# Low half of Z's state made directly behind f*c of X, first input products put at the end of the pass before, small tables loaded last

## The chip, the cores and the metric

The kernel runs on all 8 cores of one Trainium2 chip, one program on each core with its own order of columns. The time is in device microseconds (us) of the slowest core. Of the kernel before there are three timed runs: 1510.67, 1511.68 and 1512.76 us, median 1511.68 us. PE is the matrix engine, DVE the vector engine, ACT the scalar engine, POOL GpSimd, and SP the engine that issues the loads.

## The reference, cut to what matters

```
h = tokens(x, W, b, cls) ++ txt                 # patches to 128 features, then 512 text rows; batch 2
h = h + lstm1(lstm0(layernorm(h)))              # lstm0: 256 units, lstm1: 128 units, over all rows in order
h = h + moe(layernorm(h)) + layernorm(h)        # 4 groups x 8 experts of 128 -> 512 -> 128, top-2 gates

step of an LSTM:
  z = x_t @ W + b + h @ U                       # four gates i, f, g, o
  c = sigmoid(f) * c + sigmoid(i) * tanh(g)
  h = sigmoid(o) * tanh(c)                      # a row that is all zero leaves h and c alone
```

## The kernel before

**How the LSTMs are tiled.** The sequence is cut into 28 pieces of L = 131 steps. With batch 2 they are NC = 56 columns, which every core computes side by side. A piece starts from a guessed state; after a pass over all 131 steps the end state of each piece is moved one piece on and the pass is repeated. `first_pass` is a rough start over the steps 57 to 130. `lstms` runs a second pass (`WARM[1]` = (0, 25, 91)) and then a loop of full passes until the start states no longer move; here that loop runs once. The 256 units of the first LSTM are two halves, X and Y; the second LSTM is Z, one step behind. In the second pass Z runs only from step 91, in the looped pass from step 0.

**How a number is held.** A state h is given to PE as two fp16 parts, high and low = h - high. `high` (L957) writes the high part, `whole` (L961) the fp32 state, and `low` (L966) the low part; `forget` (L933) is f*c, `admit` (L937) i*g, `cell` (L949) their sum. `finish_z` makes the low part of Z and copies seven columns of Z's state to `LAT` (L971).

**What sets the order.** Every engine runs its list in the order written and waits at semaphores. In an iteration PE makes the recurrent products of X and Y (`recur`, "hist,u" in the trace, 48 products when both parts are used), then the input products of the next step (`project`, "RHS,bw" and "XN,w", 32 products), then Z's input products (28, "RHS,bw" and "hist,w") and Z's recurrent products (12). The last ones wait for `high_ready[Z]` and `low_ready[Z]`. ACT makes the gates (`fioX` and so on, L861) and the tanh of the cell (L870), and DVE does the rest. Steps of the second pass below `exact` = 25 use one part only; they are called plain here.

**Between passes** PE, ACT and DVE meet: DVE moves the states (L1016 to L1032), waits for `pe_arrived` and `act_arrived`, clears the semaphores and releases both with `next_pass`.

**Loads beside the passes.** SP first loads 18 small tables of the last stage, waits for all of them, and then loads the expert weights in chunks of 512 KB into 4 slots. During the second pass `halves` gives each of the first 36 steps half a chunk, which ACT (L885) and DVE (L999) split into fp16 parts. ACT waits for the chunk (`chunk_in`) inside the step.

`mixture` is the last stage, the experts.

Of the kernel before, what the change touches and what calls it, by code (L numbers as in the profile page):

```python
# [43 lines left out]
WARM = ((57, NEVER, NEVER), (0, 25, 91))  # L44
# [546 lines left out]
def load_chunk(sp, stage, W1, W2, c):  # L591

    n = c // 2 * CH
    to = stage[:, c % SLOTS, :]
    if c % 2 == 0:
        src = W1.rearrange("g e d h -> d (g e) h")[:, n:n + CH, :]
        return sp.dma_start(to.rearrange("p (n h) -> p n h", n=CH), src)
    src = W2.rearrange("g e (c p) d -> p (g e) c d", p=P)[:, n:n + CH, :, :]
    return sp.dma_start(to.rearrange("p (n c d) -> p n c d", n=CH, d=P), src)
# [10 lines left out]
def lstms(nc, used, XN, state, hist, hist1, w0, u0, w1, u1, bw, bias, RHS, CNT, masked, first, L, own_states, experts, b2s, small):  # L610
# [24 lines left out]
    with ExitStack() as ctx:  # L635
# [95 lines left out]

        def halves(number, j):

            return [j] if number == SPLIT_PASS and j < 2 * FIRST_CHUNKS else []

        @block.sync
        def _(sp):
            sp.wait_ge(b2_zero, 1)
            for to, src in small:
                sp.dma_start(to, src).then_inc(small_in, 16)  # L740
            sp.wait_ge(small_in, 16 * len(small))
            for c in range(FIRST_CHUNKS + SLOTS):
                if c >= SLOTS:
                    sp.wait_ge(chunk_low, 2 * (c - SLOTS + 1))
                load_chunk(sp, stage, W1, W2, c).then_inc(chunk_in[c % SLOTS], 16)
            for k in range(SLOTS):
                sp.wait_ge(chunk_in[k], 16 * len(range(k, FIRST_CHUNKS + SLOTS, SLOTS)))

# [3 lines left out]

        @block.tensor
        def _(pe):
            pe.wait_ge(zeroed, 1)

            def product(out, weights, moving, start=False, stop=False):
                return pe.matmul(out, weights, moving, start=start, stop=stop, skip_group_check=True)  # L758
# [23 lines left out]
                        mm = product(z(c, j)[:, g, :], weights, moving, stop=(k != X and part == int(full)))  # L782
                return mm

            def one_pass(plain, a, exact, az, last=False):
                def wait(sem, n):
                    if n > 0:
                        pe.wait_ge(sem, n)

                for c in (X, Y):  # L790
                    project(c, a)
                for j, t in iterations(a, az):
                    if j is not None:
                        full = j >= exact
# [27 lines left out]
                    if t is not None:  # L822
                        project(Z, t)
                        wait(high_ready[Z], t - az)
                        wait(low_ready[Z], t - az)
                        recur(Z, t, Z, 0, True)
                        recur(Z, t, Z, 1, True).then_inc(input_ready[Z], 1)
                if last:

                    pe.wait_ge(nnear_done, 1)  # L830
                    pe.matmul(pN[0:1, 0:1], nnear[:, :], ones[:, :], start=True, stop=True).then_inc(summed, 1)
# [2 lines left out]
                pe.sem_inc(pe_resumed, 1)  # L834

            def all_passes(plain):
                for a, exact, az in WARM[1:]:
                    one_pass(plain, a, exact, az)
                with pe.While(lambda: pe.value_load(go[0:1, 0:1], min_val=0, max_val=1) != 0):
                    one_pass(plain, 0, 0, 0, last=True)  # L840

            with pe.If(pe.value_load(masked[0:1, 0:1], min_val=0, max_val=1) != 0):
                all_passes(plain=False)
# [63 lines left out]
        def _(dve):  # L907
# [10 lines left out]
            def one_pass(plain, number, a, exact, az, last, next_a, next_az):  # L918
# [48 lines left out]
                            .then_inc(low_ready[c], 1)  # L967

                def finish_z(t):
                    low(Z, t)  # L970
                    nc.vector.tensor_copy(own_states[:, t * OWN:(t + 1) * OWN], whole_h[Z][:, 0:OWN])  # L971

                for j, t in iterations(a, az):
# [3 lines left out]
                        whole(Z, t - 1)  # L977
                    if j is not None:
                        forget(X, j)
                        admit(X, j)  # L980
                        forget(Y, j)
                        cell(X, j)
                        admit(Y, j)
                        keep_o(X, j)
                        cell(Y, j)
                        keep_o(Y, j)
# [19 lines left out]
                if az < L:  # L1006
                    high(Z, L - 1)
                    whole(Z, L - 1)
                    finish_z(L - 1)


# [741 lines left out]
```

## Time and profile before

| | |
|---|---|
| median of the timed runs | 1511.68 us |
| profiled execution | 1516.83 us, span 1515.0 us on core 5, the slowest |
| spans of the other cores | 1501.0 to 1513.9 us |
| PE busy | 1283.7 us, 85% of the span |
| DVE busy | 1222.3 us, 81% |
| ACT busy | 1003.3 us, 66% |

Stages of core 5: `first_pass` up to about 215 us; second pass from there to 631 us, of which the plain steps go to 296 us, full steps of X and Y alone to 486 us, and steps with Z to the end; looped pass to about 1108 us; experts to 1515 us.

A row of the timeline gives the start and the length of a group of neighbouring instructions in us, the engine, the line, the operation, what is written and read, and in brackets the idle time ahead of it and what ended it. Instructions overlap: the start of the next one, not the length, tells how fast an engine goes. Shares over the whole span hide stages with different limits, so stretches are read one by one.

### The profile page before, as it was taken

The numbers are of one execution on the slowest core, as the hardware profiler recorded it, in microseconds if no ns is written. First come the engines' busy times: TensorE is split into PE (matmuls) and PEld (weight loads), VectorE is DVE, ScalarE is ACT, GpSimd is POOL, SyncE is SP. The second block draws the span as 40 slices with busy tenths as digits, with TensorE's granted clock in tenths as the row PEclk, the third lists the DMA queues.
The fourth block names the chain that finished last, engine by engine and source line by source line (L and its number), as shares of the span: only waits on it lengthen the run. The fifth ranks groups of instructions, "written<-read, shape, count | busy, mean of one in ns | idle before, by whom it ended". The sixth has DMA issues, their size and how long they took to land. (4 is left out here: it accounts for less than half of the span.)

```text
span 1515.0 us, 86660 instructions; the slowest of 8 cores (1501.0 to 1515.0 us)
## 1 busy us (share of the span) xinstructions
PE 1283.7 (85%) x36063; PEld 1209.1 (80%) x36063; DVE 1222.3 (81%) x6570; ACT 1003.3 (66%) x4903; POOL 108.9 (7%) x254
## 2 busy tenths in 40 slices
PE   4677746788888999798899999999937999999998
PEld 3566635677778998788888988998926999999997
DVE  6799856887777877677778877887849999999998
ACT  4788836764455555455555555555619999999997
POOL 4233200000000000000000000000001111111100
PEclk9899977999999999899999999999959999999999
DMA  7100004320000000000000000000005000000000
GB/s 175 35 6 6 6 18 134 114 73 4 4 4 4 5 5 5 3 5 5 5 5 5 5 5 5 5 5 5 5 5 142 6 3 6 6 6 6 5 3 5
DMA packets 36712, 32.35 MB, mean 21 GB/s; under 512 B 3107, under 2 KB 31291, under 8 KB 36255
## 3 DMA queue, kind: packets, MB, share of 16 engines
q1 hardware_dynamic: 36304, 26.64, 6.6%
q8 instruction: 289, 4.73, 1.3%
q14 instruction: 119, 0.97, 0.2%
HBM read 25.68 MB, written 0.95 MB: 18 GB/s over the span
## 5 line engine op out<-in xcount | busy, mean ns | idle before, releaser
L758 PE MATMUL zX<-hist,u 128*128 128x56 f16 x5888 | 268.8, 188 | 67.1 <-DVE hist L957 55.9
L1416 ACT ACTIVATE hid<-pH,b1c 128x115 f32<-128x115 f32 x1024 | 273.5, 366 | 14.1 <-PE pH L1344 10.5
L758 PE MATMUL zY<-hist,u 128*128 128x56 f16 x5888 | 268.2, 188 | 9.0 <-issue 8.7
L758 PEld LDWEIGHTS zX<-hist,u 128*128 128x128 f16 x5888 | 206.6, 96 | 84.9 <-DVE hist L957 70.5
L758 PEld LDWEIGHTS zY<-hist,u 128*128 128x128 f16 x5888 | 207.4, 96 | 11.2 <-issue 10.5
L1593 DVE TENSOR_TENSOR hidp<-hid,hidp 128x460 f16<-128x460 f32 x256 | 161.2, 630 | 8.7 <-ACT hidp L1421 8.1
L758 PE MATMUL zZ<-hist,w 128*128 128x56 f16 x4104 | 152.6, 187 | 15.2 <-issue 14.7
L758 PE MATMUL zX<-XN,w 128*128 128x56 f16 x3144 | 150.1, 189 | 3.9 <-issue 3.7
L758 PE MATMUL zY<-XN,w 128*128 128x56 f16 x3144 | 149.1, 188 | 3.9 <-issue 3.6
L758 PE MATMUL zX<-RHS,bw 128*128 128x56 f16 x1048 | 134.6, 189 | 16.7 <-issue 11.1
L758 PEld LDWEIGHTS zZ<-hist,w 128*128 128x128 f16 x4104 | 133.5, 96 | 18.2 <-issue 18.2
L966 DVE TENSOR_TENSOR hist<-state,hist 128x56 f16<-128x56 f32 x647 | 137.5, 212 | 9.1 <-issue 0.7
L861 ACT ACTIVATE fioX<-zX 128x112 f32<-128x112 f32 x262 | 66.8, 255 | 109.4 <-PE zX L758 109.3
L758 PE MATMUL zY<-RHS,bw 128*128 128x56 f16 x1048 | 133.9, 188 | 0.8 <-issue 0.8
L1356 PE MATMUL pO<-room,hidp 128*115 128x128 f16 x1728 | 123.5, 222 | 9.0 <-DVE moe L1603 8.9
L758 PEld LDWEIGHTS zX<-XN,w 128*128 128x128 f16 x3144 | 124.2, 97 | 4.6 <-issue 4.4
L758 PEld LDWEIGHTS zY<-XN,w 128*128 128x128 f16 x3144 | 123.4, 96 | 5.1 <-issue 4.7
L758 PE MATMUL zZ<-RHS,bw 128*128 128x56 f16 x684 | 124.9, 187 | 0.9 <-DVE hist L966 0.9
L861 ACT ACTIVATE fioZ<-zZ 128x112 f32<-128x112 f32 x171 | 45.3, 265 | 116.3 <-PE zZ L758 116.3
L1356 PEld LDWEIGHTS pO<-room,hidp 128*115 128x115 f16 x1728 | 108.0, 133 | 15.1 <-DVE moe L1603 11.4
L758 PEld LDWEIGHTS zX<-RHS,bw 128*128 128x128 f16 x1048 | 101.4, 97 | 18.5 <-issue 18.2
L1344 PE MATMUL pH<-zTp,room 128*128 128x115 f16 x1728 | 113.2, 217 | 0.0
(229 smaller groups left out, 3591.7 us busy)
## 6 DMA issues: line engine op xcount, KB each, us to landing
stage<-in_L_ffn_W SPq DMA_DIRECT2D x32, 512.0 KB, 4.3
own<-x SPq DMA_DIRECT2D x131, 3.5 KB
room<-in_rows SPq DMA_DIRECT2D x2, 784.0 KB
stage<-in_L_attn_W SPq DMA_DIRECT2D x2, 512.0 KB, 5.5
stage<-in_L_attn_U SPq DMA_DIRECT2D x1, 1024.0 KB, 8.8
room<-in_rows SPq DMA_DIRECT2D x2, 476.0 KB
room<-in_rows SPq DMA_DIRECT2D x2, 336.0 KB
room<-in_patches SPq DMA_DIRECT2D x1, 611.0 KB
```

Source lines behind the costliest of these rows:

```text
L758: return pe.matmul(out, weights, moving, start=start, stop=stop, skip_group_check=True)
L861: nc.scalar.activation(fio[c][:, 0:2, :], z(c, j)[:, 0:2, :], ACT.Sigmoid, scale=1 / WSCALE)\
L966: nc.vector.tensor_tensor(slot(c, 1, j), whole_h[c], slot(c, 0, j), ALU.subtract)\
L1344: mm = pe.matmul(pH[n % DEPTH][:, c * TT:(c + 1) * TT], expert(n)[0][:, wp, c * P:(c + 1) * P], zTp[:, u, zp, 0:TT], start=(wp + zp == 0), ...
L1356: mm = pe.matmul(pO[n % 2][0:TT, 0:P], hidp[:, n % DEPTH, hp, c, :], expert(n)[1][:, wp, c, :], start=(c + wp + hp == 0), stop=(c == HC - ...
L1416: ins = nc.scalar.activation(hid[:, n % DEPTH, c, :], pH[n % DEPTH][:, c * TT:(c + 1) * TT], ACT.Relu, bias=b1c[:, n, c:c + 1])
L1593: nc.vector.tensor_tensor(hidp[:, n % DEPTH, 1, :, :], hid[:, n % DEPTH, :, :], hidp[:, n % DEPTH, 0, :, :], ALU.subtract).then_inc(hid_lo ...
```

## The change

Three things are done.

`low(Z, t-1)` leaves `finish_z` and stands between `forget(X, j)` and `admit(X, j)`, five DVE instructions earlier. At the end of a pass the low part is written ahead of `finish_z`.

`project` of X and Y for the first step leaves the start of `one_pass` and stands at its end, for the first step of the next pass, ahead of the meeting. The first pass in `lstms` has them ahead of it, as before. After the last pass they are made once more and not used. PE no longer waits for `zeroed`.

SP loads the chunks first, now behind `zeroed`, and the small tables after the last of the 22 chunks. The halves of chunks go to the steps 4 to 39, where they went to 0 to 35.

```diff
         def halves(number, j):
-            return [j] if number == SPLIT_PASS and j < 2 * FIRST_CHUNKS else []
+            return [j - 4] if number == SPLIT_PASS and 0 <= j - 4 < 2 * FIRST_CHUNKS else []

             sp.wait_ge(b2_zero, 1)
-            for to, src in small:
-                sp.dma_start(to, src).then_inc(small_in, 16)
-            sp.wait_ge(small_in, 16 * len(small))
+            sp.wait_ge(zeroed, 1)
             for c in range(FIRST_CHUNKS + SLOTS):
                 if c >= SLOTS:
                     sp.wait_ge(chunk_low, 2 * (c - SLOTS + 1))
                 load_chunk(sp, stage, W1, W2, c).then_inc(chunk_in[c % SLOTS], 16)
+            for to, src in small:
+                sp.dma_start(to, src).then_inc(small_in, 16)
+            sp.wait_ge(small_in, 16 * len(small))

         def _(pe):
-            pe.wait_ge(zeroed, 1)
...
-            def one_pass(plain, a, exact, az, last=False):
+            def one_pass(plain, a, exact, az, next_a, last=False):
-                for c in (X, Y):
-                    project(c, a)
                 for j, t in iterations(a, az):
...
+                for c in (X, Y):
+                    project(c, next_a)
                 if last:
                     pe.wait_ge(nnear_done, 1)
...
             def all_passes(plain):
-                for a, exact, az in WARM[1:]:
-                    one_pass(plain, a, exact, az)
+                for c in (X, Y):
+                    project(c, WARM[1][0])
+                for number, (a, exact, az) in enumerate(WARM[1:], 1):
+                    one_pass(plain, a, exact, az, (WARM + ((0, 0, 0),))[number + 1][0])
...
                 def finish_z(t):
-                    low(Z, t)
                     nc.vector.tensor_copy(own_states[:, t * OWN:(t + 1) * OWN], whole_h[Z][:, 0:OWN])
...
                         forget(X, j)
+                    if t is not None and t > az:
+                        low(Z, t - 1)
+                    if j is not None:
                         admit(X, j)
```

DVE in a step of the looped pass, before (fc is f*c, ig is i*g, `state` the cell or the whole state, `hist` a part for PE):

```order
L957 TENSOR_TENSOR hist<-fioZ,tcZ 128x56 [waits tanh_readyZ,o_readyZ]
L961 TENSOR_TENSOR state<-fioZ,tcZ 128x56
L933 TENSOR_TENSOR fcX<-fioX,state 128x56 [waits fi_readyX]
L937 TENSOR_TENSOR igX<-fioX,tgX 128x56 [waits tg_readyX]
L933 TENSOR_TENSOR fcY<-fioY,state 128x56 [waits fi_readyY]
L949 TENSOR_TENSOR state<-fcX,igX 128x56 [waits ig_readyX]
L937 TENSOR_TENSOR igY<-fioY,tgY 128x56 [waits tg_readyY]
L949 TENSOR_TENSOR state<-fcY,igY 128x56 [waits ig_readyY]
L966 TENSOR_TENSOR hist<-state,hist 128x56 [waits full_readyZ]
L971 COPY LAT<-state 128x7
L957 TENSOR_TENSOR hist<-fioX,tcX 128x56 [waits tanh_readyX,o_readyX]
```

The same place after the change:

```order
L961 TENSOR_TENSOR hist<-fioZ,tcZ 128x56 [waits tanh_readyZ,o_readyZ]
L965 TENSOR_TENSOR state<-fioZ,tcZ 128x56
L937 TENSOR_TENSOR fcX<-fioX,state 128x56 [waits fi_readyX]
L970 TENSOR_TENSOR hist<-state,hist 128x56 [waits full_readyZ]
L941 TENSOR_TENSOR igX<-fioX,tgX 128x56 [waits tg_readyX]
L937 TENSOR_TENSOR fcY<-fioY,state 128x56 [waits fi_readyY]
L953 TENSOR_TENSOR state<-fcX,igX 128x56 [waits ig_readyX]
L941 TENSOR_TENSOR igY<-fioY,tgY 128x56 [waits tg_readyY]
L953 TENSOR_TENSOR state<-fcY,igY 128x56 [waits ig_readyY]
L974 COPY LAT<-state 128x7
L961 TENSOR_TENSOR hist<-fioX,tcX 128x56 [waits tanh_readyX,o_readyX]
```

The low part of Z moved ahead of five instructions of X and Y; their number did not change.

SP at the start of `lstms`, before (`ht` to `vec` are the small tables, of which the ten of `vec` are left out; `stage` takes a chunk):

```order
L740 DMA ht<-own 128x128 [waits b2_zero]
L740 DMA b1r<-in_L_ffn_b 128x128
L740 DMA wg<-in_L_ffn_wg_group 128x4
L740 DMA wi<-in_L_ffn_wg_inner 128x4x8
L740 DMA b2s<-in_L_ffn_b 8x128 x4
...
L597 DMA stage<-in_L_ffn_W 128x2x512 [waits early_small_in]
L599 DMA stage<-in_L_ffn_W 128x8x128
```

The same place after the change:

```order
L597 DMA stage<-in_L_ffn_W 128x2x512 [waits zeroed,b2_zero]
L599 DMA stage<-in_L_ffn_W 128x8x128
L597 DMA stage<-in_L_ffn_W 128x2x512
L599 DMA stage<-in_L_ffn_W 128x8x128
L597 DMA stage<-in_L_ffn_W 128x2x512 [waits first_low]
```

The chunk loads moved ahead of all small tables, and the wait for the small tables ahead of them is gone.

## Rows read from the trace of the kernel before

**Rows 1.** Timeline at the start of `lstms`, core 5: start us, length us, what.

```profile
214.85 0.20 ACT L850 ACTIVATE table<-bias 128x1 f32<-128x1 f32 x1 [2.81 <-PEq L79]
...
215.85 0.06 DVE L912 MEMSET left<- 1x1 f32 x1
...
221.12 0.23 PE L758 MATMUL zX<-RHS,bw 128*128 128x56 f16 x1 [10.43 <-issue]
...
225.51 0.51 PE L758 MATMUL zX<-hist,u 128*128 128x56 f16 x7 [2.67 <-issue]
225.71 0.43 SPq L740 DMA_DIRECT2D vec<-in_L_ffn_gln_b  x1
...
226.05 0.27 ACT L861 ACTIVATE fioX<-zX 128x112 f32<-128x112 f32 x1 [11.00 <-PE zX L758]
...
231.18 0.38 SPq L597 DMA_DIRECT2D stage<-in_L_ffn_W  x1
...
236.36 0.63 ACT L885 ACTIVATE room<-stage 128x512 f16<-128x512 f32 x1 [8.62 <-DMA stage<-in_L_ffn_W]
236.89 0.24 ACT L861 ACTIVATE fioX<-zX 128x112 f32<-128x112 f32 x1
...
239.67 0.27 ACT L861 ACTIVATE fioX<-zX 128x112 f32<-128x112 f32 x1 [0.26 <-PE zX L758]
242.13 0.26 ACT L861 ACTIVATE fioX<-zX 128x112 f32<-128x112 f32 x1 [0.26 <-PE zX L758]
```

**Rows 2.** Busy time by stretch: PE, PEld, DVE, ACT, POOL; PE clock, DMA share, GB/s.

```profile
215.00:226.00 11.00, 2.21 (x44) 2.07 (x45) 0.41 (x4) 0.05 (x1) 0.35 (x1) 0.50 0.20 42
226.00:237.00 11.00, 4.07 (x89) 3.81 (x86) 1.47 (x8) 2.11 (x10) 0.00 (x0) 0.66 0.54 134
```

**Rows 3.** Timeline of PE at the boundary to the looped pass.

```profile
631.01 0.22 PE L758 MATMUL zX<-RHS,bw 128*128 128x56 f16 x1 [5.57 <-DVEq L1057]
...
632.50 0.56 PE L758 MATMUL zX<-hist,u 128*128 128x56 f16 x8
```

**Rows 4.** Timeline of PE at the end of the looped pass.

```profile
1107.47 0.19 PE L831 MATMUL pN<-ones,nnear 128*1 128x1 f32 x2 [5.83 <-DVE nnear L1044]
```

**Rows 5.** Timeline of PE in an undisturbed step of the looped pass.

```profile
1005.20 0.32 PE L758 MATMUL zZ<-hist,w 128*128 128x56 f16 x6
1005.55 0.47 PE L758 MATMUL zZ<-hist,u 128*128 128x56 f16 x12
1005.86 0.37 PE L758 MATMUL zX<-hist,u 128*128 128x56 f16 x8
```

**Rows 6.** Timeline of DVE in the same step.

```profile
1003.06 0.22 DVE L933 TENSOR_TENSOR fcZ<-fioZ,state 128x56 f32<-128x56 f32 x1
...
1005.06 0.22 DVE L949 TENSOR_TENSOR state<-fcY,igY 128x56 f32<-128x56 f32 x1
1005.20 0.21 DVE L966 TENSOR_TENSOR hist<-state,hist 128x56 f16<-128x56 f32 x1
...
1005.67 0.22 DVE L957 TENSOR_TENSOR hist<-fioY,tcY 128x56 f16<-128x56 f32 x1
...
1006.17 0.22 DVE L966 TENSOR_TENSOR hist<-state,hist 128x56 f16<-128x56 f32 x1
1006.36 0.22 DVE L933 TENSOR_TENSOR fcZ<-fioZ,state 128x56 f32<-128x56 f32 x1
```

**Rows 7.** Timeline of DVE in a step where it is late itself.

```profile
950.08 0.22 DVE L966 TENSOR_TENSOR hist<-state,hist 128x56 f16<-128x56 f32 x1
950.21 0.21 DVE L933 TENSOR_TENSOR fcZ<-fioZ,state 128x56 f32<-128x56 f32 x1
```

**Rows 8.** Timeline of ACT: Z's gates, end of the first and last short step.

```profile
492.73 0.27 ACT L861 ACTIVATE fioZ<-zZ 128x112 f32<-128x112 f32 x1 [0.50 <-PE zZ L758]
...
1095.70 0.27 ACT L861 ACTIVATE fioZ<-zZ 128x112 f32<-128x112 f32 x1 [0.52 <-PE zZ L758]
```

**Rows 9.** Who waited for whom, PE, from 486 to 1102 us: total us, times, longest.

```profile
PE zZ L758 <- issue: 16.5, 35, 1.1
```

More of the change, by code:

```diff
@@ L836, in all_passes @@
             def all_passes(plain):
-                for a, exact, az in WARM[1:]:
-                    one_pass(plain, a, exact, az)
+                for c in (X, Y):
+                    project(c, WARM[1][0])
+                for number, (a, exact, az) in enumerate(WARM[1:], 1):
+                    one_pass(plain, a, exact, az, (WARM + ((0, 0, 0),))[number + 1][0])
                 with pe.While(lambda: pe.value_load(go[0:1, 0:1], min_val=0, max_val=1) != 0):
-                    one_pass(plain, 0, 0, 0, last=True)
+                    one_pass(plain, 0, 0, 0, 0, last=True)
             with pe.If(pe.value_load(masked[0:1, 0:1], min_val=0, max_val=1) != 0):
@@ L1008, in one_pass @@
                     whole(Z, L - 1)
+                    low(Z, L - 1)
                     finish_z(L - 1)
```

## The prediction

> **What bounds the kernel now.** I read the table of busy time by stretch, then the timelines of single steps, since the shares over the span (PE 85%, DVE 81%) name no limit. The change touches three places, and each has its own.
>
> At the start of `lstms` PE, ACT and DVE all stand still for loads. The reader is to see three waits in [rows 1]. PE's first product comes at 221.12, though DVE is through with its clearing at 215.91 (215.85 + 0.06). PE idles 2.67 us more after the first recurrent product; "issue" means that no semaphore and no other engine explains it, and both waits stand where PE enters code that it has not run. Then the large one: ACT starts its first gates at 226.05 and the next at 236.89, 10.84 us later, because ACT waits 8.62 us for the first chunk of expert weights. SP issued that chunk only at 231.18, since it issued small tables until 225.71 and waited for them to land.
>
> At the boundary of the passes PE has waited 5.57 us for DVE's meeting and then makes the 32 input products before the recurrent ones: 631.01 to 632.50, 1.49 us [rows 3].
>
> In a step with Z, PE is nearly the limit. Twelve products take 0.31 us (1005.55 to 1005.86 [rows 5]), 0.0258 each, so the 120 of a step take 3.10. An undisturbed step lasts 3.30: the last six input products of Z begin at 1005.20 and are through at 1005.36, and the recurrent ones begin at 1005.55, 0.19 us late. What ends this wait is the low part of Z, which DVE starts at 1005.20 [rows 6]. That is the wait which the change is about. It is not in every step: most steps are longer because PE stands still inside its own list, marked "issue", 35 times and 16.5 us ahead of Z's products alone [rows 9]; there the low part is there in time. From the starts of Z's gates 56 of the 167 steps last under 3.37 us, the first ending at 492.73 and the last at 1095.70 [rows 8].
>
> **The start, part by part.** The sum is made on core 5, the slowest, in the profiled execution (span 1515.0, 1516.83 in all), 5.15 above the median of the timed runs; I take the differences over to the median.
>
> The halves begin four steps later and the chunks are issued at about 216, not 231.18. The first chunk took 5.18 us from issue to use (231.18 to 236.36), so it is there at about 221 to 226, and is wanted four steps after the first gates, past 234. Step 0 falls from 10.84 to an ordinary 2.46 (239.67 to 242.13): -8.38. Step 1, 2.78 now (236.89 to 239.67) because PE comes out of the wait at the low clock (granted 0.66 from 226 to 237 [rows 2]), becomes ordinary as well: -0.32. Together -8.7.
>
> PE without `zeroed` goes on when ACT does, at 214.85, and not at 215.91: -1.1. What follows is its own code, and it comes earlier by the same. DVE and ACT have been waiting for PE's product since before 216, so they don't take its place.
>
> Against this, the chunks now run while PE fetches its code: 42 GB/s in that stretch before, 134 GB/s in the one with the chunks [rows 2]. No row shows a first entry of code under that traffic. Below, it costs nothing; above, both waits (5.2 and 2.67) grow by the 5.18 that the first chunk needed, once. I take +1.0, near the lower end, since the small tables already ran beside both.
> A page speaks against the change here. The Trainium skill ("DMA: Bandwidth & Descriptors", section on latency and other measured facts) has HBM access at 0.2 us on average and 2 us at high load. By it, as an estimate, two fetches would come 3.6 later and not 1.0; the sum below would be -3.4. No run here shows it yet.
>
> The small tables come after the last chunk, in steps of X and Y alone, and nothing reads them before the experts. I cost them, and the four halves that go from plain to full steps, at nothing: ACT and DVE have idle time in those steps. If that cover were gone, it would be the length of a half on ACT, 0.63 [rows 1], four times: +2.5.
>
> **The boundary.** The 32 products go into PE's wait of 5.57. All of 1.49 is the upper bound; the lower is 32 x 0.0258 = 0.83, as the low clock of the restart lasts some time and the next step pays in it. I take -1.0. At the end of the last pass they are made for nothing, inside 5.83 of waiting [rows 4]: 0.
>
> **The low part of Z.** It starts five DVE instructions earlier, so PE finds it ready: at most 0.19 x 56 = -10.6. But it now stands on another path. DVE and ACT have a loop of their own: Z's f*c at 1003.06, Z's state, X, Y, the low part of Y at 1006.17, Z's f*c of the next step at 1006.36 [rows 6]. Where DVE is late itself, the last two follow in 0.13 (950.08, 950.21 [rows 7]); here it is 0.19. So this loop needs 3.30 - 0.06 = 3.24 and hides behind PE by 0.06.
> Before the change the low part of Z and the copy lie between Y's cell (1005.06) and Y's high part (1005.67), where DVE waits 0.61 for the tanh of Y anyway: they cost nothing. Behind f*c of X there is no such hole. i*g of X, both cells, the tanh and the high and low parts of Y all come 0.13 later, and the hole stays empty. The loop becomes 3.24 + 0.13 = 3.37, longer than the 3.30 of now. So 56 steps go to 3.37; summed over them that is +3.8 (mean 3.302 now, 56 x 0.068). In the 111 longer steps PE's own stalls cover it.
> Bounds: -10.6 if DVE's loop does not count, and 167 x 0.13 = +21.7 if it counts in every step.
> A page would make it worse. Rows 7 has the next instruction starting 0.13 after one that lasts 0.22. The Trainium skill ("VectorE: DVE Perf Modes", section on the DRAIN that can't be avoided) says the next operation does not start until the pipe is empty. By it the moved one would cost its whole length, 0.22, the loop 3.46, and 56 steps some +9; the trace disagrees, starts overlap.
>
> **Sum.** -8.7 - 1.1 + 1.0 - 1.0 + 3.8 = -6.0. From the median, 1511.68 - 6.0 = 1505.7. Most of it comes from one wait at the start; the edit that names the change costs a little.
>
> **Rivals.**
> - *DVE has room.* PE takes the low part early and DVE's loop hides: the 56 steps fall to about 3.15, -8.5 where I have +3.8. For it: PE's 0.19 is real. Against: the 0.06 of room in rows 6. Total -18.3, 1493.4.
> - *The traffic takes the start back.* PE's code waits until the first chunk is through: +5.2 for +1.0. For it: DMA share 0.54 with the chunks. Against: PE's code is little beside them, and the queues take turns. Total -1.8, 1509.9, no change.
> - *Slower.* X's chain is on the path in every step, as each iteration starts with X's f*c, and the extra 0.13 is paid 167 times: +21.7 for +3.8. It decides from where it costs 0.06 per step in all of them, 9.8 in total, which eats the gain of the start. Against: in steps where PE stalls, DVE idles before Z's f*c. Total +11.9, 1523.6.
> - *The change does nothing at the start*, because the first chunk is late even so. It would have to land after 234, 18 us after issue; 5.18 speaks against it. I leave it no share of its own.
>
> **How the numbers follow.** Chances: forecast 0.60, DVE has room 0.10, traffic 0.18, slower 0.12. A change of 0.2% (3.0 us, about what a measurement of this kernel can tell) is the bound: faster means below 1508.7. Of the forecast's 0.60, 0.54 lie below it (its own range 1501 to 1510), with 0.10 of the first rival: 0.64. The traffic's 0.18 and 0.06 of the forecast lie near no change, less 0.02 beyond: 0.22. Slower 0.14. The range 1498 to 1513 leaves out the far ends of the first and third rival.
>
> **What would show it.** In the changed profile: the first chunk's wait on ACT gone and step 0 at about 2.5; the first product at 220 and the wait behind the first recurrent product not much over 2.67; the looped pass starting with recurrent products; short steps at 3.37, with Z's f*c 0.13 behind the low part of Y, and no wait of PE ahead of Z's recurrent products. Wrong would be short steps at 3.15 or 3.30 or a longer mean of the long ones, or a first product after 223.

## The result, and the profile after

The changed kernel takes 1506.76 us, median of 6 runs (lowest 1505.11), where the kernel before took 1512.22 in the same session. The ratio of comparable runs is 0.9958, 95% interval 0.994 to 0.9976: faster by 6.3 us, and by 3.6 to 9.1 at the interval's ends. (The medians are over all runs; the ratio leaves out two executions of the changed kernel and one of the kernel before, at 1548 to 1561 us, in which a die ran at a lower clock.) The forecast was -6.0 us and 1505.7. The total is met, but the terms are not: some are off by 2 to 7 us and cancel, so that the total is met is in part luck.

The profiled execution took 1507.03 us. First, the head of its page and the busy time by engine:

```profile
span 1505.2 us, 86725 instructions; the slowest of 8 cores (1489.5 to 1505.2 us)
PE 1280.3 (85%) x36095; PEld 1207.6 (80%) x36095; DVE 1229.7 (82%) x6570; ACT 1000.9 (66%) x4903; POOL 108.8 (7%) x254
```

The slowest core is now core 2, not core 5. PE and DVE are as busy as before to within 8 us, so what changed is mostly waiting. Since one core's figures carry luck, the stages are taken as medians over the 8 cores, from the starts of ACT's gates in the trace (us; core 5 in brackets). The first row counts from the start of DVE's clearing, 215.49 on core 5 of the kernel before:

| stage | before | after | difference |
|---|---|---|---|
| start of DVE's clearing to the first gates | 10.66 (10.56) | 13.75 (14.09) | +3.1 |
| step 0 of the second pass | 8.42 (10.84) | 2.46 (2.37) | -6.0 |
| steps 1 to 3 | 7.64 (7.60) | 6.88 (6.77) | -0.8 |
| steps 4 to 24 | 51.53 | 51.30 | -0.2 |
| steps 25 to 39 | 42.94 | 42.96 | 0.0 |
| steps 40 to 90 | 145.46 | 145.66 | +0.2 |
| steps 92 to 129, with Z | 131.0 | 131.3 | +0.3 |
| boundary of the passes, to the first gates | 13.65 | 12.24 | -1.4 |
| the same with step 0 of the looped pass | 16.74 | 15.58 | -1.2 |
| looped pass, steps 1 to 130 | 453.7 | 450.6 | -3.1 |
| end of the pass to the experts | 21.5 | 21.5 | 0.0 |
| experts | 397.2 | 397.2 | 0.0 |

The looped pass scatters by 1 to 5 us (standard deviation) from core to core, and the steps 92 to 129 by 1 to 2.5, so these rows alone prove nothing. Step 0 lasts 6.8 to 11.6 us on the cores of the kernel before, and 2.4 to 2.5 after. The start scatters by up to 1, the rest by some 0.3 on most cores.

**The start.** Timeline of core 5 after the change, at the place of [rows 1]:

```profile
217.06 0.41 SPq L597 DMA_DIRECT2D stage<-in_L_ffn_W  x1
...
219.61 0.47 SPq L599 DMA_DIRECT2D stage<-in_L_ffn_W  x1
220.63 0.23 PE L758 MATMUL zX<-RHS,bw 128*128 128x56 f16 x1 [8.93 <-issue]
228.61 0.32 PE L758 MATMUL zX<-XN,w 128*128 128x56 f16 x3 [7.75 <-issue]
...
230.06 0.56 PE L758 MATMUL zX<-hist,u 128*128 128x56 f16 x8
230.65 0.26 ACT L865 ACTIVATE fioX<-zX 128x112 f32<-128x112 f32 x1 [14.54 <-PE zX L758]
...
233.02 0.26 ACT L865 ACTIVATE fioX<-zX 128x112 f32<-128x112 f32 x1 [0.69 <-PE zX L758]
```

Step 0 is 2.37 us (230.65 to 233.02), as foreseen; the 8.62 us for the first chunk are gone. But PE, which in [rows 1] waited 2.67 us behind 33 products, now makes a single product and waits 7.75 us for nothing that the profile names. Busy time by stretch, in the columns of [rows 2]:

```profile
215.00:226.00 11.00, 0.23 (x1) 0.10 (x1) 0.69 (x5) 0.20 (x1) 0.51 (x1) 0.50 0.65 171
226.00:237.00 11.00, 7.09 (x179) 6.65 (x179) 4.08 (x24) 4.17 (x24) 0.00 (x0) 0.71 0.10 29
```

The chunks' traffic, 134 GB/s in the second stretch before, now fills the first at 171 GB/s, where PE enters new code: one matmul in 11 us.

**The boundary**, PE on core 5, the answer to [rows 3]. The looped pass starts with recurrent products:

```profile
620.03 0.24 PE L758 MATMUL zY<-XN,w 128*128 128x56 f16 x3
625.02 0.55 PE L758 MATMUL zX<-hist,u 128*128 128x56 f16 x8 [4.75 <-DVEq L1064]
```

**A step with Z.** Who waited for whom on core 5, 490 to 1095 us (engine, line, releaser: total us, times, longest), the answer to [rows 4] and [rows 9]:

```profile
PE zZ L758 <- issue: 14.4, 32, 0.8
PE zY L758 <- issue: 8.9, 23, 0.5
PE zX L758 <- issue: 6.8, 22, 0.5
PE pN L833 <- DVE nnear L1051: 5.0, 1, 5.0
```

The waiting marked "issue" has not gone; the wait at the end of the pass took up the unused products, 5.0 for 5.83. DVE and PE in one step of the looped pass, core 5, in the place of [rows 5 to 7]:

```profile
1002.00 0.22 DVE L970 TENSOR_TENSOR hist<-state,hist 128x56 f16<-128x56 f32 x1
1002.14 0.21 DVE L937 TENSOR_TENSOR fcZ<-fioZ,state 128x56 f32<-128x56 f32 x1
...
1003.37 0.21 DVE L937 TENSOR_TENSOR fcX<-fioX,state 128x56 f32<-128x56 f32 x1
1003.50 0.21 DVE L970 TENSOR_TENSOR hist<-state,hist 128x56 f16<-128x56 f32 x1
1003.62 0.21 DVE L941 TENSOR_TENSOR igX<-fioX,tgX 128x56 f32<-128x56 f32 x1
...
1004.13 0.32 PE L758 MATMUL zZ<-hist,w 128*128 128x56 f16 x6
1004.29 0.47 PE L758 MATMUL zZ<-hist,u 128*128 128x56 f16 x12
1004.75 0.38 PE L758 MATMUL zX<-hist,u 128*128 128x56 f16 x8
...
1005.36 0.22 DVE L970 TENSOR_TENSOR hist<-state,hist 128x56 f16<-128x56 f32 x1
1005.49 0.21 DVE L937 TENSOR_TENSOR fcZ<-fioZ,state 128x56 f32<-128x56 f32 x1
```

This is the forecast's picture to 0.02 us. PE's recurrent products of Z follow the input ones by 0.16 (1004.13, 1004.29), not by 0.35 as in [rows 5]. The low part stands 0.13 behind f*c of X and pushes i*g another 0.12 back, Z's f*c stands 0.13 behind the low part of Y, and the step lasts 3.35 (1002.14 to 1005.49). PE now loses its time one place later: the products of X begin 0.46 behind those of Z, which take 0.31. But how often does a step look so? That is the question of the experiments on Z.

### The profile page after: what moved, and what is told of

The parts are those of the page before. It is cut to its first block and busy times, and to the rows that moved or that the text cites. A ratio compares the mean times of both kernels' runs of the same rounds, so it can differ in the third digit from the quotient of the medians.

```text
span 1505.2 us, 86725 instructions; the slowest of 8 cores (1489.5 to 1505.2 us)
## 1 busy us (share of the span) xinstructions
PE 1280.3 (85%) x36095; PEld 1207.6 (80%) x36095; DVE 1229.7 (82%) x6570; ACT 1000.9 (66%) x4903; POOL 108.8 (7%) x254
## 5 line engine op out<-in xcount | busy, mean ns | idle before, releaser
L758 PE MATMUL zZ<-hist,w 128*128 128x56 f16 x4104 | 151.6, 187 | 12.6 <-issue 12.3
L758 PEld LDWEIGHTS zX<-XN,w 128*128 128x128 f16 x3156 | 123.4, 96 | 10.4 <-issue 10.1
L874 ACT ACTIVATE tcX<-state 128x56 f32<-128x56 f32 x262 | 65.3, 249 | 65.6 <-DVE state L953 58.3
```

Of the source, the lines that this page charges most:

```text
L874: nc.scalar.activation(tc[c][:, :], cells[c], ACT.Tanh).then_inc(tanh_ready[c], 1)
```

## Experiments

Each is the kernel before or after with one edit. "Ratio" is to the kernel before on the same chip, with its 95% interval. The stages are medians over 8 cores of the profiled run.

| kernel | ratio | start | steps 1 to 130, looped |
|---|---|---|---|
| changed kernel, again | 0.9957 (0.9939 to 0.9975) | 13.3 | 451.3 |
| e1_lowz_only | 1.0009 (0.9991 to 1.0028) | 10.1 | 452.9 |
| e2_lowz_back | 0.9981 (0.9964 to 0.9999) | 13.5 | 454.4 |
| e3_chunks_after_gates | 0.9925 (0.9909 to 0.9942) | 9.2 | 454.2 |
| the same, again | 0.9936 (0.9918 to 0.9955) | 9.2 | 452.4 |
| e4_lowz_in_hole | 0.9957 (0.994 to 0.9975) | 13.2 | 453.5 |
| e5_gate_and_hole | 0.9914 (0.9896 to 0.9931) | 9.3 | 450.9 |
| e6_halves_back | 0.9961 (0.9942 to 0.9979) | 13.8 | 451.6 |
| e7_zeroed_back | 0.9957 (0.9929 to 0.9985) | 14.3 | 451.9 |
| e8_traffic | 1547.84 us, one run | 9.3 | 481.8 |
| e9_gate_lowz_back | 0.9943 (0.9922 to 0.9964) | 9.2 | 453.9 |
| e10_projects_back | 0.9926 (0.9908 to 0.9944) | 8.0 | 453.2 |

### The start: chunks held back

The changed kernel, with SP's first chunk issued only after the first gates:

```diff
-            sp.wait_ge(zeroed, 1)
+            sp.wait_ge(chunks_go, 1)
...
                         gates(X, j)
+                        if number == SPLIT_PASS and j == 0:
+                            act.sem_inc(chunks_go, 1)
```

> The changed kernel, but SP issues the first chunk when ACT has made the gates of step 0, so that no chunk runs while PE fetches its first code. Theory (the traffic of the chunks holds PE's second code block back): the wait behind PE's first input products falls from 8 to 9 us to about 3, the time from DVE's clearing to the first gates from 13.7 (median of the cores) to about 9.6; the first chunk takes 5 us and is wanted 9.8 us later, so no new wait; time 4 us less than the changed kernel, 9 to 10 less than before. Rival (PE's code is late for a reason of its own, such as where its blocks begin): 13.7 stays, time equal to the changed kernel. Second rival: the first chunk lands late and ACT waits for it at step 4, which takes the gain back.

Core 5 of the second run of this kernel, timeline and then the first stretch of [rows 2]:

```profile
220.22 0.23 PE L759 MATMUL zX<-RHS,bw 128*128 128x56 f16 x1 [8.90 <-issue]
223.20 0.32 PE L759 MATMUL zX<-XN,w 128*128 128x56 f16 x3 [2.76 <-issue]
...
225.24 0.26 ACT L866 ACTIVATE fioX<-zX 128x112 f32<-128x112 f32 x1 [9.51 <-PE zX L759]
225.35 0.41 SPq L597 DMA_DIRECT2D stage<-in_L_ffn_W  x1
```

```profile
215.00:226.00 11.00, 3.02 (x61) 2.90 (x62) 0.85 (x7) 0.96 (x7) 0.51 (x1) 0.50 0.03 7
```

At 7 GB/s in the place of 171, PE's wait is 2.76 instead of 7.75 (medians 3.1 and 7.0), and the start falls from 13.75 to 9.2. Step 0 stays at 2.4: the chunks, issued at 225.35 and wanted four steps later, are still in time. That the traffic of the chunks holds up PE's code is shown. It does so ahead of the transfer, not in it: the 16 KB that end this wait (queue q8, of which more below) start 4.9 us after the first product in the changed kernel and 0.6 here, then take 1.0 to 1.3 us in both, and PE goes on 2.4 to 2.7 us after they start (medians). The ratio falls from 0.9958 to 0.9925, and 0.9936 in the second run, whose interval still overlaps the changed kernel's a little.

### The start: the halves four steps earlier

```diff
-            return [j - 4] if number == SPLIT_PASS and 0 <= j - 4 < 2 * FIRST_CHUNKS else []
+            return [j] if number == SPLIT_PASS and j < 2 * FIRST_CHUNKS else []
```

> The changed kernel with the halves of chunks back in the steps 0 to 35. The first chunk is issued at about 216 and the first gates come only at 229, so it has landed: no wait of ACT, step 0 at about 2.7, time equal to the changed kernel. Rival (the four steps of delay are what removed the wait): step 0 back at 7 us or more, time 4 us above the changed kernel.

Step 0 stays at 2.4, steps 1 to 3 go from 6.88 to 7.24, and the ratio is the changed kernel's. With the chunks issued first, the shift by four steps is worth 0.4 us; it was the order of the loads that removed the 8.62. The four halves moved into full steps cost nothing that shows.

### The start: PE's wait for the clearing put back

```diff
         def _(pe):
+            pe.wait_ge(zeroed, 1)
```

> The changed kernel with PE's wait for DVE's clearing back. Theory A (my forecast: PE fetches its code 1.1 us earlier without it): from DVE's clearing to the first gates 1.1 us more than in the changed kernel (13.75), so 14.9 us. Theory B (the later entry of PE's code falls behind more of the chunks, or the first wait is hidden beside the clearing): no more than 0.4 us away from 13.75. Ratio to before 0.9958 to 0.9966 by either.

```profile
222.32 0.23 PE L759 MATMUL zX<-RHS,bw 128*128 128x56 f16 x1 [10.99 <-issue]
228.63 0.32 PE L759 MATMUL zX<-XN,w 128*128 128x56 f16 x3 [6.08 <-issue]
```

The first product comes 6.4 us after the start of the clearing (median), and 4.1 without the wait. So it costs 2.3 there, more than the 1.1 of waiting, since PE's first code now also falls among the chunks. But most comes back: the next wait shrinks from 7.0 to 5.3, as PE gets there when the chunks are further on. At the gates 0.5 us are left against the changed kernel's first profile (14.3 and 13.75) and 1.0 against its second (13.3), between the 1.1 of the one expectation and the 0.4 of the other. My -1.1 was read rightly at the first product (5.23 before, 4.10 after), and is worth 0.5 to 1.0 at the end that counts.

### The start and the boundary: the input products back at the start of a pass

On the kernel with held chunks (e3_chunks_after_gates, run again beside it):

```diff
+                for c in (X, Y):
+                    project(c, a)
                 for j, t in iterations(a, az):
...
-                for c in (X, Y):
-                    project(c, next_a)
...
-                for c in (X, Y):
-                    project(c, WARM[1][0])
```

> The kernel with its chunks held back until the first gates, once more, as the common base of the next two. Both theories: start stage 9 to 9.7 us, boundary 12.2 us, ratio to before 0.991 to 0.994.

> The same base, with the first input products back at the start of each pass. Theory A (the products come out of the wait at full worth): boundary stage 13.6 us instead of 12.2, and in the start stage no change, since there the products stand in the same place in both; ratio 0.0009 slower than e3_again. Theory B (they only cost the difference of the clock, my forecast): boundary 13.2 us, 0.0007 slower. Neither forecasts a difference that the ratio can show; the stage of the trace decides.

```profile
220.30 0.23 PE L759 MATMUL zX<-RHS,bw 128*128 128x56 f16 x1 [8.62 <-issue]
...
221.80 0.23 PE L759 MATMUL zX<-hist,u 128*128 128x56 f16 x1
223.85 0.51 PE L759 MATMUL zX<-hist,u 128*128 128x56 f16 x7 [1.83 <-issue]
224.40 0.26 ACT L864 ACTIVATE fioX<-zX 128x112 f32<-128x112 f32 x1 [8.36 <-PE zX L759]
...
623.77 0.22 PE L759 MATMUL zX<-RHS,bw 128*128 128x56 f16 x1 [5.57 <-DVEq L1065]
...
625.26 0.55 PE L759 MATMUL zX<-hist,u 128*128 128x56 f16 x8
```

At the boundary the products are worth nearly their whole 1.49 (623.77 to 625.26): the stage is 13.68 here and 12.3 with them moved. At the start both expectations missed. I had written that nothing would change there, and the stage is 7.96 against 9.18. The reason stands in the rows: the second piece of code arrives some 3.3 us after the first product in either kernel (220.30 to 223.85, and 220.22 to 223.20 above; medians 3.3 and 3.3). Here 33 products are made meanwhile; with the products ahead of the pass the border falls behind the first product, and 32 of them come after the wait. So the edit takes 1.4 at the boundary, gives 1.2 back at the start and 0.2 in the loop's first step (2.90 against 3.10): its sum is nothing, and the ratios (0.9926 and 0.9936) say no more. The order in which PE makes the products is the same in both. But PE's list has a branch for masked rows ahead of the one that runs here, and with the products at the end of a pass that branch holds 32 more of them; the border moved by just 32 products, from behind the 33rd to behind the first. So the border's place may be no more than where the code happens to lie. No run tests that.

### The low part of Z: alone, and taken back

Kernel before with this edit alone (e1_lowz_only), and the changed kernel, or the one with held chunks, with it undone (e2_lowz_back, e9_gate_lowz_back):

```diff
                 def finish_z(t):
-                    low(Z, t)
...
                         forget(X, j)
+                    if t is not None and t > az:
+                        low(Z, t - 1)
+                    if j is not None:
                         admit(X, j)
...
                     whole(Z, L - 1)
+                    low(Z, L - 1)
                     finish_z(L - 1)
```

> The kernel before with one edit alone: the low part of Z behind f*c of X. Theory (the longer DVE loop of 3.37 us binds only where two or more short steps follow each other, because a stalled step lets DVE catch up): short steps at 3.10 to 3.28 and a group at 3.37, none at 3.29; the looped pass between the gates of its steps 1 and 130 (median over the cores 453.7 us before, 450.6 in the changed kernel) comes to about 450.6; time 3 to 5 us less than before. Rival (the looped pass got shorter because the input products moved and shifted PE's list against its code blocks): the looped pass stays at 453.7, time equal to before. The step as I predicted it: looped pass 2 to 3 us longer.

> The changed kernel with the low part of Z back in its old place. Theory: short steps back at 3.29, looped pass back to about 453.7 us, time about 2.5 us less than before (start and boundary alone). Rival (shift of the code blocks): looped pass 450.6, time 5.5 us less than before.

> The same, with the low part of Z back in finish_z. Theory A (the low part of Z is worth nothing on either side, because the code blocks of PE set the mean of the steps): ratio within 0.0015 of e3_again, looped stage within 3 us of it (450 to 455). Theory B (the early low part of Z gains a little: 3.5 us, as the pair after against e2_lowz_back said): 0.0023 slower than e3_again. My own forecast's +3.8 us would make it 0.0025 faster.

The first expectation missed: e1_lowz_only was to be 3 to 5 us faster, and its interval reaches only to -1.4. Three pairs differ in this alone: 1.0009 against 1; 0.9958 against 0.9981; 0.9936 against 0.9943. The early low part is worth +1.4, -3.5 and -1.1 us by them, -1 in the mean, with intervals of 3 to 4 each. The forecast's +3.8 is at the very end of the first pair's interval (4.2) and outside the reach of the mean. The last pair kept to the first of its two expectations, within 0.0015 and within 3 us of looped pass, but its interval does not exclude the second (0.0023). The lengths of the steps, from the starts of Z's gates on all cores (some 1336 steps a run, 167 a core), say more:

| kernel | under 3.28 | 3.28 to 3.345 | 3.345 to 3.42 | longer | mean |
|---|---|---|---|---|---|
| before | 0 | 513 | 65 | 758 | 3.509 |
| e9_gate_lowz_back | 0 | 516 | 71 | 749 | 3.517 |
| e2_lowz_back | 0 | 469 | 72 | 795 | 3.519 |
| changed kernel | 387 | 42 | 138 | 770 | 3.478 |
| changed kernel, again | 291 | 47 | 211 | 787 | 3.499 |
| e1_lowz_only | 311 | 37 | 142 | 848 | 3.507 |
| e3, again | 318 | 43 | 209 | 769 | 3.493 |
| e4_lowz_in_hole | 284 | 102 | 101 | 849 | 3.511 |

With the low part late, short steps are pinned at 3.29, and not one of 4,008 is under 3.28. With it early there are three heaps: at 3.10, which is PE's 120 products without a pause, at 3.25, and at 3.36, the loop of DVE. The last takes only 24 to 38% of the short steps of the changed kernel's two profiles.

But Z's gates follow PE, and PE can now run ahead of DVE and fall back again. DVE's own loop, from the start of one f*c of Z to the next, shows the limit directly (looped pass, 128 steps a core, 1024 a run). The 3.28 of the kernels with the low part late is set by PE's wait for it, as DVE alone needs 3.24:

| kernel | shortest | under 3.28 | 3.28 to 3.345 | 3.345 to 3.38 | longer | mean |
|---|---|---|---|---|---|---|
| before | 3.28 | 0 | 346 | 40 | 638 | 3.525 |
| e2_lowz_back | 3.28 | 0 | 349 | 45 | 630 | 3.522 |
| e9_gate_lowz_back | 3.28 | 3 | 371 | 44 | 606 | 3.522 |
| changed kernel | 3.35 | 0 | 0 | 515 | 509 | 3.486 |
| changed kernel, again | 3.35 | 0 | 0 | 532 | 492 | 3.492 |
| e1_lowz_only | 3.35 | 0 | 0 | 463 | 561 | 3.516 |
| e3, again | 3.35 | 0 | 0 | 477 | 547 | 3.510 |
| e4_lowz_in_hole | 3.23 | 212 | 61 | 65 | 686 | 3.515 |

So with the low part behind f*c of X no DVE loop is shorter than 3.34 in any run, and in the changed kernel half of them are within 0.03 of the shortest. The forecast's limit is there, and it binds in more steps than the forecast gave it. The gain comes from the longer ones. A shortest loop now lasts 0.07 more (3.36 for 3.29), which is 9 us in 128; but what the steps last beyond it falls from 30 us a core to 16 to 20 (128 x (3.525 - 3.29), and 3.486 to 3.516 less 3.36). PE needs 3.10 of the 3.36 and so can make up some of a stop: where PE stopped for over 0.25 us within a loop, the loop stayed at its shortest (3.29 or 3.36, within 0.03) 5 times in 640 before, and 145 times in 615 after.

By Z's gates, the short steps fall from 3.31 to 3.26 in the mean, some 0.04 in about 70 steps a core: 3 us. The mean over all steps is 3.478 to 3.523 in the eight profiles with the low part early and behind f*c of X (3.498 in the mean), and 3.515 in the three with it late: 167 x 0.017 = 2.8 us, with an uncertainty of about 2 from their scatter. Together with the pairs' -1 I put the gain at 0 to 3 us. My +3.8 was wrong, and with it most likely its sign.

### The low part of Z in DVE's hole

If DVE's loop is what 3.36 means, the low part between i*g of Y and the cell of Y should cost it nothing. The changed kernel with

```diff
                         forget(X, j)
-                    if t is not None and t > az:
-                        low(Z, t - 1)
-                    if j is not None:
                         admit(X, j)
...
                         keep_o(X, j)
+                    if t is not None and t > az:
+                        low(Z, t - 1)
+                    if j is not None:
                         cell(Y, j)
```

> The changed kernel with the low part of Z put behind i*g of Y, where DVE waits 0.12 us for that result before the cell of Y. Theory of two loops: DVE's loop stays at 3.24 us, and the low part still comes just before PE wants it (2.69 + 0.36 us behind the start of Z's recurrent products, wanted at 3.10), so the group of steps at 3.37 (107 of some 1340 on the 8 cores) falls below 3.28, most to 3.12 to 3.25; looped pass 1.5 to 3 us below the changed kernel's 450.6. Rival (DVE's loop is not what made the 3.37): that group stays. Second rival: the low part is now late for PE by up to 0.05, short steps at 3.15 to 3.18 and no gain.

Timeline of DVE, core 5, one step:

```profile
941.28 0.22 DVE L937 TENSOR_TENSOR fcZ<-fioZ,state 128x56 f32<-128x56 f32 x1
...
943.03 0.21 DVE L941 TENSOR_TENSOR igY<-fioY,tgY 128x56 f32<-128x56 f32 x1
943.16 0.21 DVE L970 TENSOR_TENSOR hist<-state,hist 128x56 f16<-128x56 f32 x1
943.28 0.21 DVE L953 TENSOR_TENSOR state<-fcY,igY 128x56 f32<-128x56 f32 x1
...
944.39 0.22 DVE L970 TENSOR_TENSOR hist<-state,hist 128x56 f16<-128x56 f32 x1
944.52 0.21 DVE L937 TENSOR_TENSOR fcZ<-fioZ,state 128x56 f32<-128x56 f32 x1
```

The loop is 3.24 (941.28 to 944.52) with Z's f*c 0.13 behind the low part of Y, just what [rows 6, 7] gave by subtraction before the change. And the low part costs 0.12 and no more on a full engine: i*g of Y, the low part and the cell of Y start at 943.03, 943.16 and 943.28. In the table of DVE's loops the shortest is now 3.23, and 65 are left where the changed kernel has 515: the rival that DVE's loop did not make the 3.36 is refuted. Yet the mean step is 3.511 and the ratio 0.9957, where the changed kernel has 0.9958, and the looped pass is 453.5, not 1.5 to 3 us below 450.6 as expected. The loop became 0.12 shorter, the time did not move, and what the steps last beyond their shortest rose to 36 us a core. Something else fills it up.

### What fills it up: PE's code

Some nine in ten of PE's "issue" waits over 0.25 us end 2.3 to 2.9 us after an instruction transfer of 16 KB starts on queue q8, and 2.6 in the median. Over the 130 steps of the looped pass there are 121 or 122 of these in every kernel, so their mean distance (3.72 to 3.76 us) is only the length of the pass over again and shows no pace of its own. The tenth part that is closest together has 3.40 to 3.47 in all kernels without added loads, whatever their steps; PE's products alone would need 3.33 a block (130 x 3.10 / 121). PE stops for 38 to 48 us in each looped pass (from the start of one product to the next, where that is over 0.25 us, median over cores: some 42 before, 38 to 41 after, 41 with the low part back and 48 in the hole; the idle time that the profile marks "issue" is 23 to 30 of it). So what a shorter loop gives goes into the waits for code, and a longer loop hides some of them.

To see whether the delivery itself can be moved, e8_traffic is the kernel with held chunks whose SP loads the last chunk 150 times more beside the passes, one at a time, into a slot where it changes nothing:

```diff
+            last = FIRST_CHUNKS + SLOTS - 1
+            for r in range(150):
+                load_chunk(sp, stage, W1, W2, last).then_inc(small_in, 16)
+                sp.wait_ge(small_in, 16 * (len(small) + r + 1))
```

> The changed kernel with the chunks after the gates of step 0, and SP loading the last chunk again and again (150 loads of 512 KB, one at a time, about 125 GB/s) through the rest of the second pass and the looped pass; nothing reads those loads. Theory A (code blocks set the pace): a block that takes 2.6 us from the start of its transfer to PE going on now takes over 3, so blocks come every 4.2 us or more and the looped pass grows from 453 by 50 us or more, while the steps of X and Y alone, 80 products long, grow little. Theory B (PE's products and DVE's loop set it, code is beside): looped pass within 5 us of 453.

Core 5 by stretch, in the columns of [rows 2]: steps of X and Y alone, then the looped pass while the loads run, and after they are over:

```profile
400.00:480.00 80.00, 66.18 (x2290) 62.33 (x2286) 57.54 (x339) 39.70 (x227) 0.00 (x0) 1.00 0.43 119
...
640.00:950.00 310.00, 265.06 (x9760) 257.37 (x9756) 239.26 (x1548) 165.08 (x980) 0.00 (x0) 1.00 0.47 133
1000.00:1090.00 90.00, 85.97 (x3124) 83.27 (x3121) 74.39 (x494) 51.07 (x313) 0.00 (x0) 1.00 0.02 5
```

The same stretch in the two runs of the kernel with held chunks, without the added loads:

```profile
640.00:950.00 310.00, 289.28 (x10581) 280.21 (x10577) 255.66 (x1677) 176.66 (x1059) 0.00 (x0) 1.00 0.02 5
640.00:950.00 310.00, 294.53 (x10708) 284.86 (x10704) 255.71 (x1693) 177.24 (x1072) 0.00 (x0) 1.00 0.02 5
```

Who waited for whom in e8_traffic, core 5, 490 to 1095 us:

```profile
PE zZ L763 <- issue: 28.2, 44, 1.1
PE zY L763 <- issue: 23.6, 39, 1.1
PE zX L763 <- issue: 20.1, 35, 1.8
```

At 120 products a step, the 9760 are 81.3 steps in 310 us, 3.81 us each; without the added loads they are 88.2 and 89.2 steps, 3.52 and 3.47 each; and with the traffic over 3124 products give 26.0 steps in 90 us, 3.46 each. It is all in PE's "issue" waits, 71.9 us where the changed kernel has 30.1: the looped pass is 27 to 30 us longer, and the steps 92 to 129 of the pass before it 11 to 13. The clock is 1.00 in every row. Over the looped pass a block comes every 3.98 us, and every 4.1 while the loads run (3.81 x 130 / 121). The steps 40 to 90 of X and Y alone do not change (145.5 to 149.6, other kernels to 149.0), though 119 GB/s run beside them too (400 to 480 us). So the code's delivery is on the path where PE is nearly full, and it is sensitive to what else moves. This is one run, but its difference is many times the scatter of the stage. The size was overrated, since I had expected 50 us or more in the looped pass and blocks every 4.2; the other view, that no more than 5 us would come of it, is refuted.

### The two together, and the changed kernel again

The held chunks and the low part in the hole in one kernel (e5_gate_and_hole), and the changed kernel run again beside it:

> The changed kernel with both: chunks issued after the gates of step 0, and the low part of Z in the hole ahead of the cell of Y. By now two theories stand. A (PE's code blocks set the pace of the looped pass: about 119 blocks of 3.74 us whatever waits lie between them): as the late chunks alone, ratio 0.992 to 0.993, looped pass 453 us; the shorter DVE loop of 3.24 adds nothing that can be measured. B (waits and loops add up): the hole saves another 2 to 3 us, ratio below 0.991.

> The changed kernel again, beside the others on the same chip. Ratio 0.996 as before; start about 13.7 us, step 0 at 2.46, looped pass 450 to 454 us (the spread of this stage over cores and runs is about 4 us, so its 450.6 of the first profile may have been luck: theory A says 453).

The first takes 1500.95 us, ratio 0.9914: better than the kernel before, and than the changed one (0.9957 in the same session, its interval from 0.9939, the other's up to 0.9931). Against the held chunks alone (0.9925, 0.9936) and against those with the products back (0.9926) the intervals overlap; that the hole adds anything is not shown. The result, 0.9914 with a looped pass of 450.9 us, lies between what the two theories expected and decides for neither. The second has its start at 13.3 us, near the expected 13.7, and its looped pass at 451.3, inside the expected 450 to 454.

## Why the prediction came out right, and where it was wrong

**What bounds the kernel: right as far as it went.** Each of the three places holds the wait that [rows 1, 3, 5, 6] showed. How far PE's waits for code take up what a step gains was not in it.

**Steps 0 to 3, forecast -8.7.** Core 5 gives -9.3 (step 0 -8.47, steps 1 to 3 -0.83), the median core -6.7. The mechanism was right. The step that failed is the carrying over of one core to all: [rows 1] show the core with the second longest step 0 of eight (6.8 to 11.6 us, median 8.42). The two cores with the longest step 0 (11.6 and 10.8 us) are also the two slowest of the profiled run (1513.9 and 1515.0 us), so core 5 was slowest in part because this wait was long on it.

**PE without `zeroed`, forecast -1.1.** -1.13 at the first product, 0.5 to 1.0 at the gates.

**Chunks beside PE's first code, forecast +1.0.** The term was mis-sized. From the first product to the arrival of the second piece of code it was 4.7 us before, 7.2 after and 3.3 with nothing on the queues (medians). So the chunks cost 2.5 more than the small tables did, and the small tables themselves cost 1.4; in e1_lowz_only, whose small tables run at the same place, it was 4.0, by which the two costs are 3.2 and 0.7. So they are known to about 0.7. That the small tables ran beside PE's code before, which I took for a reason to stay low, was the sign of the cost. Of what would show it, the first product came at 220.6 as said, and the wait behind it, which was to be not much over 2.67, was 7.75. The rival "the traffic takes the start back" put 5.2 here; the 2.5 lie between it and my 1.0. The Trainium skill ("DMA: Bandwidth & Descriptors", section on latency and other measured facts) has HBM access at 2 us instead of 0.2 at high load, from which I estimated 1.8 for each of two fetches. The trace has 3.9 on one fetch (3.3 to 7.2, idle queues against the chunks), and on the other, ahead of the first product, none in the changed kernel, but some 1.2 with `zeroed` back (2.3 less the 1.1 of waiting).

**A cost that the sum did not hold.** The 32 products in front of the second pass used to be made while the second piece of code was on its way. Now they come behind it: +1.5. I had costed the move at the boundary and at the end of the loop, and not at the first of its three places. [rows 1] showed 33 products and then 2.67 of waiting that they shorten, but not that the border would move, since PE makes these products first in either kernel. The prediction's step that failed is "What follows is its own code, and it comes earlier by the same".

**The boundary, forecast -1.0.** -1.4 at the first gates, close to the upper bound of 1.49; the next step gives 0.2 of it back, so -1.2 remains, and -1.0 between e10_projects_back and e3_again. The forecast had this payback in the next step. Whether the low clock makes it was not tried.

**The low part of Z, forecast +3.8.** The limit of DVE's loop was right to 0.02 us (3.35 after, and 3.24 with the low part in the hole), and it binds in half of the steps of the looped pass. What failed is the step "In the 111 longer steps PE's own stalls cover it": it left those steps as they were. Freed of its wait for Z, PE has 0.26 us in hand in a step of 3.36 and makes up part of its stops there, so that what the steps last beyond DVE's shortest loop fell from 30 us a core to 16 to 20, more than the 9 that the longer loop costs. The rival that DVE has room (-8.5) is refuted by the same rows, as no loop is under 3.34. Measured is 0 to -3 us. The third rival's +21.7 is refuted by e1_lowz_only (its interval ends at +4.2). The Trainium skill ("VectorE: DVE Perf Modes", section on the DRAIN that can't be avoided) has the next operation wait for the empty pipe, and adds that one which is not held starts earlier. By the first, as an estimate, the moved one would cost 0.22; the trace shows again 0.12 to 0.13 between the starts of operations of 0.21, which agrees with the second.

**The sum** as measured, median core: -6.7 (steps 0 to 3) - 1.1 (first product) + 2.5 (traffic) + 1.5 (products behind the code) - 1.2 (boundary) = -5.0, and 0 to -3 for Z: -5 to -8, against -6.3 by the ratio. That the forecast's -6.0 comes so near is luck: there are two errors on one side, 2.0 too much gain in steps 0 to 3 and 3.0 too little cost at the start, and one on the other, 4 to 7 too much cost for Z.

Of the code, the Trainium skill ("Runtime: NRT & Kernel Launch", section on instruction fetch mechanics) says that instructions are prefetched in sequence in 16 KiB lines, that this is hidden because they are issued more slowly than they are filled, and that a taken branch out of the window forces a stall. The last agrees with the first wait of [rows 1], where PE enters a new stage (10.43 us idle). The middle does not hold in the steps with Z, where 23 to 30 us of PE's idle time in one looped pass are "issue" waits of over 0.25 us, nine in ten of them behind such a transfer.

## What to carry to other kernels

Where an engine enters code that it has not run, keep the large loads off the queues until it is in: here one semaphore, raised behind the first gates, was worth 4 to 5 us of the start, beside the 6.3 of the whole change. When work is moved, ask at every place where it stood what wait it was covering there, and look again after the edit at where the waits for code fall, since they can move with it. And a wait of 0.2 us a step in a chain of coupled engines is not worth its product with the number of steps: measure the loop of each engine by its own starts, since its shortest value shows the limit that holds, and ask how much of the other engine's stops that limit hides.

## What the runs showed of the hardware

- PE's code comes in transfers of 16 KB, 121 or 122 in the 130 steps of the looped pass, and where PE waits it goes on some 2.6 us after one starts. The closest tenth of them were 3.40 to 3.47 us apart in every kernel without added loads. Whether 3.4 is a limit of the delivery or of PE's own pace was not told apart.
- With 133 GB/s of loads beside it the steps took 3.81 us instead of 3.47 and 3.52, which is a block every 4.1 us. In the start, with 171 GB/s, the second block was there 7.2 us after the first product instead of 3.3; the delay stood ahead of its transfer, which started after 4.9 us instead of 0.6 and took 1.0 to 1.3 in both.
- On a full DVE an operation of 0.21 us (128 x 56) adds 0.12 to 0.13 us: with the low part in the hole the shortest loop is 3.23, and behind f*c of X it is 3.35.
